# Holding back the stores of four heads until the first stack has landed, and moving GpSimd's first power and zeroing

## What was changed

SyncE waits until all four parts of the first stack have landed before it issues the stores of the other four heads. GpSimd computes one more power, of constants, into the tile of the first reciprocal deviation, before the first statistics are there; the second batch's deviation comes before the zeroing of the value tiles, and the zeroing waits until both deviations are done. The constants' semaphore counts one more everywhere.

```diff
             store_halves(0, 0, slice(0, HG), k_first, q_first)
             sp.wait_ge(fixed_rows[0], 1)
             load_stack(0, 0, 0, 0, k_first, q_first)
+            sp.wait_ge(stack_loaded[0], 64)
             store_halves(0, 0, slice(HG, HEADS))
             load_values(0, 0, 0)
             load_values(1, 0, 1)
...
             pool.wait_ge(s_const, 4)
+            pool.tensor_tensor(rstd[0][:, :], eps[:, :], expo[:, :], ALU.pow).then_inc(s_const, 1)
+            pool.wait_ge(s_const, 5)
             deviation(0, 0)
             pool.affine_select(out=ident[:, :], in_=ident[:, :], compare_op=ALU.not_equal, fill=1.0,
                                base=0, pattern=[[-1, P]], channel_multiplier=1).then_inc(s_const, 1)
+            deviation(1, 1)
+            pool.wait_ge(rstd_done, 2)
             for j in range(2):
 
                 pool.memset(v_t[j][:, :, :, :], 0.0).then_inc(s_const, 1)
-            pool.wait_ge(s_const, 7)
+            pool.wait_ge(s_const, 8)
             for j in range(2):
                 pool.memset(v_t[j][:, :, :, HD:HD + 1], 1.0).then_inc(s_const, 1)
-            deviation(1, 1)
             pool.wait_ge(xn_done, 2)
...
-            act.wait_ge(s_const, 9)
+            act.wait_ge(s_const, 10)
...
-            pe.wait_ge(s_const, 9)
+            pe.wait_ge(s_const, 10)
```

## The computation

```python
def _L0_xattn_ref(q, k, v):              # q: 16 x 128 x 512, k = v = ctx
    h = 8                                # heads of 16 rows
    qh = q.reshape(b * h, d // h, m)
    kh = k.reshape(b * h, d // h, -1)
    vh = v.reshape(b * h, c // h, -1)
    qk = jnp.einsum('bdm,bdn->bmn', qh, kh) * scale
    sm = jax.nn.softmax(qk, axis=-1)
    ret = jnp.einsum('bmn,bcn->bcm', sm, vh)
    return ret.reshape(b, c, m)
...
x = x + jnp.tanh(g_xattn[0]) * _L0_xattn_ref(_layernorm(x, axis=-1), ctx_2048, ctx_2048)
x = x + jnp.tanh(g_ffn[0]) * _L0_ffn_ref(_layernorm(x, axis=-1), ...)   # router, 16 experts, shared expert
return x
```

## Baseline

| | |
|---|---|
| time before, median of 3 | 1123.96 us (1123.54 to 1124.72) |
| the profiled execution's own time | 1125.15 us |
| its span | 1123.4 us |
| TensorE busy | 1094.6 us, 97% of the span |
| VectorE, ScalarE, GpSimd busy | 72%, 47%, 51% |
| chain that ended last | TensorE 63% of the span |
| TensorE busy from 32 to 38 us, 60 to 90 us | 5.91 of 6 us, 30.00 of 30 us |
| normalisation on VectorE (line 734), first and second | 1.45 us, 0.55 us |
| power on GpSimd (line 488), first, median of 16 | 1.06 us, 0.55 us |
| load of a query stack, issue to landing, start of the kernel | 4.3 us in the median |

### Profiler output for the unedited kernel

One profiled execution on the slowest core, in us unless ns is written; L12 is line 12 of the kernel. 1 busy time (PEld: TensorE's weight loads), 2 busy tenths in 40 slices (PEclk: granted clock), 3 DMA queues, 4 the chain that ended last, 5 costly groups with the idle time before them and its releaser, 6 DMA issues.

```text
span 1123.4 us, 21490 instructions
## 1 busy us (share of the span) xinstructions
PE 1094.6 (97%) x5718; PEld 738.5 (66%) x5719; DVE 811.1 (72%) x1164; ACT 529.0 (47%) x1055; POOL 569.3 (51%) x624
## 2 busy tenths in 40 slices
PE   2999999999999999999999999999999999999998
PEld 1344444444444448887888878888888888878887
DVE  5799999999999329753443566666666666649887
ACT  1588888888888731111111144444444444421110
POOL 3235544554453313057668257665845756148762
PEclk9999999999999999999999999999999999999999
DMA  8667777777776029934564166667675676433665
GB/s 225 170 182 211 219 222 207 202 236 202 212 202 187 30 77 405 375 139 165 200 222 169 66 197 216 195 182 228 183 223 180 188 222 180 139 105 104 181 195 185
DMA packets 138864, 214.34 MB, mean 191 GB/s; under 512 B 16192, under 2 KB 61760, under 8 KB 138816
## 3 DMA queue, kind: packets, MB, share of 16 engines
q1 hardware_dynamic: 108062, 131.11, 39.5%
q0 software_dynamic: 18016, 61.88, 17.6%
q10 hardware_dynamic: 12738, 20.76, 5.5%
HBM read 117.48 MB, written 91.75 MB: 186 GB/s over the span
## 4 chain that ended last, share of the span: by engine, by line
PE 63%; DVE 0%; ACT 0%; issue 0%
PE score_ps L144 21%; PE score_ps L1763 19%; PE d_ps L1789 10%; PE d_ps L1720 8%; PE o_ps L1720 3%; PE d_ps L1777 1%; PE o_ps L1777 1%; PE o_ps L1672 0%; PE o_ps L1675 0%; DVE y_all L1526 0%; PE score_ps L1684 0%; DVE th L1618 0%; PE o_ps L1692 0%; DVE hid L1623 0%; PE o_ps L1691 0%; ACT th L1379 0%
## 5 line engine op out<-in xcount | busy, mean ns | idle before, releaser
L742 DVE TENSOR_REDUCE maxima<-score_ps 128x2 f32<-128x1024 f32 x256 | 302.4, 1216 | 25.9 <-PE score_ps L856 25.7
L689 ACT ACTIVATE probs<-sb_ps 128x512 f32<-128x512 f32 x512 | 270.3, 595 | 54.8 <-PE sb_ps L883 54.5
L144 PE MATMUL score_ps<-yn_t,w_split 128*128 128x512 f32 x1056 | 254.7, 398 | 0.0
L1763 PE MATMUL score_ps<-w_split,x_split 128*128 x948 | 246.9, 398 | 0.0
L144 PEld LDWEIGHTS score_ps<-yn_t,w_split 128*128 128x128 f32 x1056 | 197.1, 188 | 51.8 <-issue 5.6
L1763 PEld LDWEIGHTS score_ps<-w_split,x_split 128*128 128x128 f32 x948 | 172.2, 188 | 32.5
L856 PE MATMUL score_ps<-places,q_stack 48*128 48x512 f32 x512 | 167.4, 482 | 22.4 <-DMA q_stack<-q_dram 17.3
L883 PE MATMUL sb_ps<-q_stack,places 50*128 50x512 f32 x512 | 172.8, 444 | 0.8 <-ACT probs L689 0.7
L1221 POOL CAST w_split<-w_raw 128x1024 fp32r<-128x1024 f32 x63 | 66.9, 1062 | 180.5 <-POOLq L1321 107.3
L1226 POOL TENSOR_TENSOR w_split<-w_raw,w_split 128x1024 fp32r<-128x1024 f32 x63 | 153.3, 2433 | 4.1
L894 PE MATMUL o_ps<-probs,v_t 128*17 128x512 f32 x1024 | 137.4, 609 | 0.0
(11 more groups left out here) (158 smaller groups left out, 1181.8 us busy)
## 6 DMA issues: line engine op xcount, KB each, us to landing
xs_dram<-zero SPq DMA_DIRECT2D x1, 20224.0 KB, 58.7
res_dram<-stage ACTq DMA_DIRECT2D x79, 256.0 KB, 2.5
places<-k_dram SPq DMA_DIRECT2D x64, 192.0 KB, 3.5
q_stack<-q_dram SPq DMA_DIRECT2D x64, 192.0 KB, 4.0
stage<-xs_dram SPq DMA_DIRECT2D x160, 64.0 KB, 2.3
h_split<-xs_dram SPq DMA_DIRECT2D x156, 64.0 KB, 2.3
w_raw<-in_L_ffn_w_gate_dram POOLq DMA_DIRECT2D x16, 512.0 KB, 4.4
w_raw<-in_L_ffn_w_up_dram POOLq DMA_DIRECT2D x16, 512.0 KB, 6.8
```

Source lines behind the costliest of these rows:

```text
L144: mm = pe.matmul(dst[i], w[:, k, f * P:(f + 1) * P], self.yn_t[:, b, k, t * self.SPAN:(t + 1) * self.SPAN], start=(k == 0 and n == 0), sto ...
L689: act.activation(probs_of(s.q, c)[:, head(j)[2], :], sb_ps[:, bank_of_score(s, e), :], ACT.Exp, scale=SCALE).then_inc(exp_done, 1)
L742: dve.tensor_reduce(maxima[q % 2][:, :].rearrange("p (h u) -> p u h", u=8)[:, u, :], sa_ps[:, pair_of_unit(q, g, u), :, :], AX_X, ALU.max) ...
L1763: mm = pe.matmul(gu_ps[j], x_split[j][:, b, k, :], w_split[:, bass.ds(at + (a * 3 * ex.PIECE + k * 2 * FE), 2 * FE)], start=(n == 0), stop ...
```

## Timing with the edit

New time over old: 1.0032, so close to no change.

| | before | with the change |
|---|---|---|
| median time | 1123.58 us (7 runs, 1122.83 to 1124.72) | 1127.55 us (7 runs, 1126.75 to 1128.47) |
| ratio | 1 | 1.0032, 95% interval 1.0022 to 1.0042 |
| span of the profiled execution | 1123.4 us | 1126.3 us |
| TensorE busy | 1094.6 us | 1093.9 us |

The account below looks back on a forecast made before the run. TensorE, busy 97% of the span, sets the end, so only the start of its dense stretch counts. Terms -1.6 + 2.7 - about 0.3 gave near +0.8 us: 1124.7 us, within 1122.3 to 1126.7.

Parts of the forecast that it names:

- -1.6 + 2.7 - about 0.3, near +0.8: Whole start: scores 1.6 us earlier, other heads' stores 2.7 us later, about 0.3 us slack in issue order; net near +0.8 us.
- Holding the stores back brings the first stack home 0.5 us sooner: First stack's load: with the other stores held back, it may land some 0.5 us sooner.
- The start gets 1.6 us shorter: Before the first scores: normalisation 0.9 us, early power 0.2 and held stores 0.5 less; scores start near 15.7 us.
- TensorE waits about 2.1 us for the second stack: Second stack's first use: landing near 26.8 us, needed at 24.7; the wait eats the gain, net +0.5 us.
- The maxima rows land near 33.6 us: Before the first transposed scores: SyncE sends its half about 31.4 instead of 29.5 us; landing near 33.6 instead of 32.2.
- The third and fourth stacks late as well gives 1127.0 us: Strongest slower case: no relief in the queue, third and fourth stacks also late, 1127.0 us; slower overall got 0.14.
- Dense from there, so some +1 us stays: After the first transposed scores: TensorE is dense, so some +1 us of delay stays to the end.

## Looking back

### Why the prediction was wrong

The prediction was 1124.7 us with a range to 1126.7; measured was 1127.55 us. It had the chain right: a shorter start, then a late second stack, then late maxima rows. It took the hold for a plain shift of the queue and did not name the empty DMA engines that go with it. The step that failed most is the last one, the landing of the maxima rows, and the sum behind it: the gains were taken too large, the delays too small, and one gain was counted twice.

**The main cause.** SyncE's wait for the first stack makes the whole slowdown. With that wait alone in the kernel before, the time was 1129.45 us against 1124.12 us; with only GpSimd's moves it was 1123.45 us; with the hold ended after the stack's key loads instead of after its query loads it was 1124.46 us. During the wait the DMA engines ran dry: between 15.0 and 17.1 us their busy share was 0.03, where the kernel with the shorter hold had 1.01. SyncE's later transfers of the start all stand on one queue behind the held stores, so the second stack came late (TensorE waited 3.02 us for it, and had not waited before) and the maxima rows as well. From the first scores to the first transposed scores it took 15.36 us before and 19.43 us with the change.

**"-1.6 + 2.7 - about 0.3, near +0.8": the start's gain was taken off twice.** The 2.7 us by which the stores were to go out later already had the 1.6 us of the earlier start taken off (4.3 less 1.6). The sum takes them off again. The forecast's own chain gives +1.4 us at the maxima rows (33.6 against 32.2 us), and +1.9 us if the time from sending to landing is kept at the 2.73 us of the trace of before (29.50 to 32.23). Measured, the first transposed scores started 2.91 us later (35.59 against 32.68).

**"Holding the stores back brings the first stack home 0.5 us sooner": wrong.** From the end of the last load's issue to the first scores it took 4.40 us with the stores right behind it (12.92 to 17.32) and 4.45 us without them (11.71 to 16.16). With only GpSimd's moves, where the stores again followed at once, it was 4.30 us (12.20 to 16.50). The stores were issued behind the load and did not slow it. The hold bought nothing.

**"The start gets 1.6 us shorter": mis-sized, and 1.1 us of it was not the change's.** The forecast took 0.9 us from a shorter first normalisation, 0.2 from an early power and 0.5 from the held stores. The trace showed 1.16 us in all. But the kernel with SyncE's wait alone, with GpSimd untouched, also started its scores at 16.22 us. So the long first power (1.06 us) and the long first normalisation (1.45 us) that I read in the one trace of before do not come in every execution of that code: with GpSimd untouched the same two took 0.58 and 0.53 us. In the trace of before, GpSimd's power began at 4.92 us, 0.08 after VectorE's two-input subtraction; in the runs where it began with the subtraction or up to 0.41 us ahead of it, it took 0.55 to 0.58 us, also without an early power. With GpSimd's part in, it still took 1.10 us in the two traces where it began 0.01 us behind. The timeline of the run with SyncE's wait alone shows the good order:

```profile
4.79 0.58 POOL L489 TENSOR_TENSOR rstd<-var_eps,expo 128x1 f32<-128x1 f32 x1
4.82 0.70 DVE L733 TENSOR_TENSOR places<-y_all,places 128x512 fp32r<-128x512 f32 x1 [0.45 <-ACT places L623]
...
5.44 0.53 DVE L735 TENSOR_SCALAR xn<-y_all,mean_var,rstd 128x512 f32<-128x512 f32 x1
5.63 1.27 POOL L536 MEMSET v_t<- 128x512 f32 x2
```

Here the zeroing began 0.19 us after the normalisation, as in the trace of before, but this time the zeroing was the slower of the two (1.27 us for what took 0.98). So for this pair the order of the starts does not tell which of the two is slowed, and what does was not found. The Trainium skill, GPSIMD Engine Reference, Specifications, says that GpSimd's SBUF interfaces are shared with VectorE, with contention for VectorE instructions in a two-port mode or with two SBUF inputs. The traces agree with it: beside VectorE's subtraction, which has two SBUF inputs, the same power took 0.55 us or 1.10 us. The moved zeroing now meets the second normalisation, which took 0.55 us before (10.96) and 0.83 us after the change (9.61), and 1.29 us in another execution of the changed kernel. So what GpSimd's moves are worth by themselves is at most about the 0.7 us that their own run shows, with an interval that includes no gain at all (ratio 0.9984 to 1.0002).

**"TensorE waits about 2.1 us for the second stack": too small.** I forecast the stores 2.7 us later and the stack landed 26.8 us. They were 3.09 us later (16.05 against 12.96), mostly because the start gained 0.44 us less than forecast, and the stack landed at 27.74: its last load's issue ended at 22.68, so landing took 5.06 us, where I had taken 4.3 from the median of the start. A median over loads is not the duration of the one that matters.

**"The maxima rows land near 33.6 us": the largest miss.** They landed at 35.56. SyncE sent its half at 32.27, not 31.4, since it sat in the third stack's load, whose query part had to wait for the second batch's stores until 31.44 (27.86 before). Landing then took 3.3 us, where the forecast had left 2.2 us and the trace of before 2.73 us. With the rows sent ahead of that load, the stretch from first scores to first transposed scores fell from 19.43 to 17.18 us in one pair of traces and from 18.99 to 17.56 us in a second pair; side by side the time was 1127.03 us against 1128.22 us, a difference that the intervals do not prove. So in the traces 1.4 to 2.25 us of the 3.6 to 4.1 us lost in this stretch hang on the order of that queue, and the rest comes with the late second stack.

**"The third and fourth stacks late as well gives 1127.0 us": not what happened.** This was the forecast's way to a slower time, and it lay above its own range. After the wait for the second stack, TensorE waited for no other stack in the trace after the change; its one further wait for a DMA before 60 us was the 1.54 us for the maxima rows.

**"Dense from there, so some +1 us stays": the form was right, the size followed the miss.** After the first group the work ran 2.65 us late (SyncE's first load of residual rows went out at 45.75 against 43.10 us), after 57 us it ran 1.9 us late, and the span ended 2.9 us late. The 0.75 us fits TensorE's change of speed, at about 50 us before and 51 us after: with the work 2.65 us late and the change of speed only about 1 us late, some 1.65 us of slow work was done at nearly twice the speed, which is 0.8 us by estimate. Of the other 1.0 us, about 0.65 appeared near 150 us, where TensorE waited 0.33 us for maxima rows, and the rest after 382 us; what made them was not tried. The medians differ by 4 us and the traces by 2.9 us, since the profiled execution of the kernel before was itself long for its kernel (1125.15 us against a median of 1123.58).

### What to carry to other kernels

Before holding transfers back to clear the way for an urgent one, look at whether they are issued ahead of it or behind it. Behind it they cost it nothing here, and the hold left the DMA engines empty from the urgent load's last traffic to the first traffic of the next store, about 2 us. Follow a delay through all that stands on the same queue in program order: the small transfer at its end (the maxima rows here, 8 KB) carried a large part of the loss. Write each time of such a chain on one clock, so that a gain is not taken off twice. And do not read a saving out of one trace where two engines begin within 0.1 us of each other: a second execution may fall the other way.

### What the runs showed of the hardware

**The level of TensorE's clock early in the kernel.** It cannot be read from the granted clock alone in the first 50 us. The eight value products of 512 columns took 1.91 us at one level and 1.05 us at the other. In the kernel before, the granted clock reads 1.00 from the start, yet these products still took 1.91 us at 48.20 and 1.05 us at 51.01 us:

```profile
48.20 1.91 PE L894 MATMUL o_ps<-probs,v_t 128*17 128x512 f32 x8
...
51.01 1.05 PE L894 MATMUL o_ps<-probs,v_t 128*17 128x512 f32 x8
```

After the change they took 1.91 us at 47.43, 1.22 at 50.85 and 1.05 at 52.91. With SyncE's wait alone, the profile does show the lower level (0.50, 1.2 GHz), after three microseconds in which TensorE was busy for 0.65, 0.64 and 0.51 us. It had been at the higher level for a short while before that: the four small products of the values' transposes took 0.46 us there at 43.28 us and 0.69 us in the kernel before. The products of 51.06 us still took 1.91 us:

```profile
44.00:45.00 1.00, 0.65 (x3) 0.30 (x5) 0.62 (x1) 1.00 (x4) 0.92 (x2) 1.00 0.00 0
...
46.00:47.00 1.00, 0.51 (x2) 0.50 (x4) 1.00 (x2) 0.52 (x2) 0.80 (x3) 0.76 0.07 12
...
51.00:52.00 1.00, 1.00 (x10) 0.16 (x8) 1.00 (x1) 0.90 (x2) 0.00 (x0) 0.50 0.99 379
...
53.00:54.00 1.00, 1.00 (x9) 0.60 (x10) 0.34 (x1) 0.37 (x1) 0.00 (x0) 0.83 0.91 229
```

The lasting rise came at about 50 us in the trace of before, 51 us after the change, 53 us with the wait alone, 48 us with the shortened hold and 46.8 us with GpSimd's part alone. Between 43 and 68 us, measured against the trace of before, the kernel with GpSimd's part alone gained a further 1.8 us and the one with the shortened hold 1.4 us, and the wait alone lost 0.2 us. That is as large as the effect of many a small change. It may be part of why the wait alone was 1129.45 us and the whole change 1127.55 to 1128.22 us with nearly the same first 36 us; no run tests it.

The Trainium skill, TensorE: Matmul & The Clock Gate, Seeing it yourself, says that the clock gate's events in traces have been seen to be unreliable on trn2. The trace agrees: 1.00 stands beside products that took 1.8 times as long as the later ones.

**A slower stretch in two traces, in the experts.** Two of the eight traces lost about 2.1 us between 640 and 980 us, the one with GpSimd's part alone and the second one of the whole change, with TensorE busy for 339.3 of the 340 us and a granted clock of 1.00. From the first transposition on VectorE at this place to the last, the kernel before and then GpSimd's part alone:

```profile
638.83 2.05 DVE L1607 STREAM_TRANSPOSE score_ps<-stage 128x512 f32<-128x512 f32 x2
...
976.09 1.10 DVE L1607 STREAM_TRANSPOSE score_ps<-h_split 128x512 f32<-128x512 f32 x1
```

```profile
636.86 2.06 DVE L1610 STREAM_TRANSPOSE score_ps<-stage 128x512 f32<-128x512 f32 x2
...
976.18 1.11 DVE L1610 STREAM_TRANSPOSE score_ps<-h_split 128x512 f32<-128x512 f32 x1
```

A lead of 1.97 us is gone, and both spans are 1123.4 us. The gate and up products of line 1763 took 400 ns each instead of 398 between 700 and 960 us. The whole change did it in one of its two traces, so the change does not decide it; what does was not found. One traced span therefore cannot judge a change of 1 or 2 us at the start; the stretch at the start, and the median of many times, can.
